# A two-batch attention and routed low-rank layer on eight cores: the first tiles' work placed ahead of the branches, and three transfers reordered

## What was changed

1. TensorE, ScalarE and VectorE do the work of slots 0 to 23 (norms, transposes and evictions of blocks 0 to 7, K jobs 0 to 7) ahead of the branch by place, in code common to all places. The branch now stands between slot 23 and slot 24. GpSimd and SyncE branch where they did.
2. The store of chunk 0's transposed rows no longer stands first on SyncE's queue. The queue waits until block 7 of x is in; after the second K store it waits for the last piece of Wk before the store of chunk 0; chunk 1's store moves behind the third K store.
3. The V bias is loaded before, not behind, the reload of chunk 1's transposed rows.

```diff
+FIRST = 24
...
 def prog_sync(E, P):
-            xnt_store(0)
+            E.wait_ge(s_x4[3], 16)
             for m in range(8):
                 k_store(m)
                 if m == 1:
+                    E.wait_ge(s_wk[7], 16)
+                    xnt_store(0)
+                if m == 2:
                     xnt_store(1)
                 if m == 5:
                     transposes(2)
...
-            xt_load(1)
             for i in range(3):
                 E.wait_ge(s_kst[i], 16 * len(range(i, nk, 3)))
             E.dma_start(out=rf(BVB_AT, D), in_=bv_i).then_inc(s_bv, 16)
+            xt_load(1)
...
-        def prog_tensor(E, P):
-            nch = len(P.chunks)
-            E.wait_ge(s_id, 16)
-
-            seen_w, seen_c = -1, set()
-            for s_, (kind, n, half) in enumerate(P.slots):
+        def k_slots(E, P, lo, hi):
+            before = [P.kord[n] for kind, n, _ in P.slots[:lo] if kind == "K"]
+            seen_w = max([kc // 2 for _, kc in before], default=-1)
+            seen_c = {c for c, _ in before}
+            for s_, (kind, n, half) in enumerate(P.slots[:hi]):
+                if s_ < lo:
+                    continue
...
+        def prog_tensor(E, P):
+            nch = len(P.chunks)
+            k_slots(E, P, FIRST, len(P.slots))
...
         @block.tensor
         def _(E):
+            E.wait_ge(s_id, 16)
+            k_slots(E, places[0], 0, FIRST)
             by_place(E, prog_tensor)
...
+        def row_stats(E, i):        # body of ln_stats before
...
+        def row_norm(E, i):         # body of ln_norm before
...
-            ln_stats(0)
-            for i in range(P.e):
-                if i < 7 and i != 3:
-                    ln_stats(i + 1)
-                ln_norm(i)
-                if i >= 7 or i == 3:
-                    ln_stats(i + 1)
+            ln_stats(8)
+            for i in range(8, P.e):
                 ln_norm(i)
+                ln_stats(i + 1)
...
         @block.vector
+            row_stats(E, 0)
+            for i in range(8):
+                if i < 7 and i != 3:
+                    row_stats(E, i + 1)
+                row_norm(E, i)
+                if i == 3:
+                    row_stats(E, 4)
             by_place(E, prog_vector)
...
         @block.scalar
         def _(E):
+            E.wait_ge(s_mset, 2)
+            row_rstd(E, 0)
+            k_evictions(E, places[0], 0, FIRST)
             by_place(E, prog_scalar)
```

More of the change, by code:

```diff
@@ L223, in build_nc @@
     places = [Place(p) for p in range(4)]
+    assert all(P.slots[:FIRST] == places[0].slots[:FIRST] for P in places)
+    assert places[0].slots[FIRST - 1] == ("T", 7, 1)
     with ExitStack() as ctx:
@@ L905, in _ @@
         def _(E):
+            E.wait_ge(s_id, 16)
+            k_slots(E, places[0], 0, FIRST)
             by_place(E, prog_tensor)
+        def row_stats(E, i):
+            b = i % 2
+            if 4 <= i < 8:
+                E.wait_ge(s_x4[i % 4], 16)
+            else:
+                E.wait_ge(s_x[i % 4], 16 * (i // 4) if i >= 8 else 16)
+            if i >= 2:
+                E.wait_ge(s_nrm, i - 1)
+            for k in range(4):
+                E.bn_stats(bst[:, b * 24 + k * 6: b * 24 + (k + 1) * 6],
+                           xs_of(i)[:, k * 512:(k + 1) * 512]).then_inc(s_bn, 1)
+            E.wait_ge(s_bn, 4 * (i + 1))
+            E.bn_aggr(mv[:, 2 * b: 2 * b + 2], bst[:, b * 24:(b + 1) * 24]).then_inc(s_mv, 1)
+        def row_norm(E, i):
+            b = i % 2
+            E.wait_ge(s_rstd, i + 1)
+            x = xs_of(i)
+            E.tensor_scalar(x, x, mv[:, 2 * b:2 * b + 1], rsd[:, b:b + 1],
+                            op0=ALU.subtract, op1=ALU.mult).then_inc(s_nrm, 1)
         def prog_vector(E, P):
@@ L913, in ln_stats @@
             def ln_stats(i):
[L914 to L927, removed]
-            def ln_norm(i):
[L930 to L934, removed]
-            ln_stats(0)
-            for i in range(P.e):
-                if i < 7 and i != 3:
-                    ln_stats(i + 1)
+                if i < nx:
+                    row_stats(E, i)
+            def ln_norm(i):
+                row_norm(E, i)
+            ln_stats(8)
+            for i in range(8, P.e):
                 ln_norm(i)
-                if i >= 7 or i == 3:
-                    ln_stats(i + 1)
+                ln_stats(i + 1)
             def v3(ap, n):
@@ L1117, in _, with row_rstd, k_evictions @@
                          ).then_inc(s_mset, 1)
-            by_place(E, prog_vector)
[L1121 to L1133, removed]
+            row_stats(E, 0)
+            for i in range(8):
+                if i < 7 and i != 3:
+                    row_stats(E, i + 1)
+                row_norm(E, i)
+                if i == 3:
+                    row_stats(E, 4)
+            by_place(E, prog_vector)
+        def row_rstd(E, i):
+            b = i % 2
+            E.wait_ge(s_mv, i + 1)
+            E.activation(out=lnv[:, b:b + 1], in_=mv[:, 2 * b + 1:2 * b + 2], func=AF.Ln,
+                         bias=cst[:, 1:2]).then_inc(s_ln, 1)
+            E.wait_ge(s_ln, i + 1)
+            E.activation(out=rsd[:, b:b + 1], in_=lnv[:, b:b + 1], func=AF.Exp, scale=-0.5
+                         ).then_inc(s_rstd, 1)
+        def k_evictions(E, P, lo, hi):
             acts = {4: [4], 5: [5], 6: [6], 7: [7]}
@@ L1139, in prog_scalar @@
                 acts.setdefault(first + 3 * (i % 4), []).append(i)
-            ln_act(0)
-            for s_, (kind, n, half) in enumerate(P.slots):
+            for s_, (kind, n, half) in enumerate(P.slots[:hi]):
+                if s_ < lo:
+                    continue
                 if kind == "T":
                     if n < 3 and half == 0:
-                        ln_act(n + 1)
+                        row_rstd(E, n + 1)
                     E.wait_ge(s_kmm, s_ + 1)
@@ L1153, in prog_scalar @@
                 for i in acts.get(n, []):
-                    ln_act(i)
+                    row_rstd(E, i)
                 m = n // 4
@@ L1162, in prog_scalar, with ln_act @@
                              bias=bks[:, kc:kc + 1]).then_inc(s_kev, 1)
+        def prog_scalar(E, P):
+            nch = len(P.chunks)
+            nx = P.e + P.nb
+            def ln_act(i):
+                row_rstd(E, i)
+            k_evictions(E, P, FIRST, len(P.slots))
             E.wait_ge(s_aw_mm, 1)
```

## The program it belongs to

```python
xn = _layernorm(x)                                  # x: (2, 8192, 2048) f32
q = (xn @ Wq + bq).reshape(b, h, t, dh)             # 16 heads of 128
k = (xn @ Wk + bk).reshape(b, t, h, dh).transpose(0, 2, 3, 1)
v = (xn @ Wv + bv).reshape(b, t, h, dh).transpose(0, 2, 1, 3)
weights = softmax(q @ k / sqrt(dh) + causal_mask)
attn = (weights @ v).transpose(0, 2, 1, 3).reshape(b, t, h * dh) @ Wo + bo
sc = xn @ Wr.T                                      # 32 experts of rank 16
m = top2_mask(sc); g = softmax(sc) * m; g = g / (g.sum(-1) + 1e-8)
ffn = einsum('bts,btsr,srh->bth', g, einsum('bth,shr->btsr', xn, U), V)
out = x + attn + ffn * (0.9 + 0.2 * (g @ sigmoid(attr @ Wa[0])))
```

## Where the time went without the edit

| | us |
|---|---|
| median of 3 runs | 3013.97 (3010.19 to 3158.72) |
| the profiled execution | 3008.5, span of its slowest core (core 3) 3006.9 |
| spans of cores 0 to 3 | 2946.2, 2983.6, 2987.1, 3006.9 |
| spans of cores 4 to 7 | 2937.4, 2981.6, 3003.6, 3004.3 |
| TensorE busy, core 3 | 2945.7 (98%) |
| mean granted clock, cores 3, 6, 7 | 0.997, 0.994, 0.996 |

### Profiler output for the unedited kernel

One profiled execution on the slowest core, in us unless ns is written; L12 is line 12 of the kernel. 1 busy time (PEld: TensorE's weight loads), 2 busy tenths in 40 slices (PEclk: granted clock), 3 DMA queues, 4 the chain that ended last, 5 costly groups with the idle time before them and its releaser, 6 DMA issues.

```text
span 3006.9 us, 51443 instructions; the slowest of 8 cores (2937.4 to 3006.9 us)
## 1 busy us (share of the span) xinstructions
PE 2945.7 (98%) x21884; PEld 1732.7 (58%) x21884; DVE 540.2 (18%) x1028; ACT 1123.1 (37%) x1098; POOL 61.4 (2%) x119
## 2 busy tenths in 40 slices
PE   5999999999999999999999999999999999999999
PEld 2444444444444444444444444488888888888844
DVE  3222222222111222222222221000000000000023
ACT  2222222222221000000000001399999999999900
POOL 1000000000000000000000000000000000000000
PEclk9999999999999999999999999999999999999999
DMA  9797978979975464332332222262242241131453
GB/s 168 159 196 156 168 167 162 152 182 159 174 144 135 98 147 113 87 103 71 95 95 84 92 65 106 65 233 80 96 137 79 90 130 65 67 124 66 69 150 111
DMA packets 288902, 363.99 MB, mean 121 GB/s; under 512 B 174545, under 2 KB 240274, under 8 KB 279698
## 3 DMA queue, kind: packets, MB, share of 16 engines
q1 hardware_dynamic: 267346, 271.24, 32.4%
q0 software_dynamic: 16560, 79.83, 16.6%
q10 hardware_dynamic: 4752, 9.44, 1.1%
HBM read 276.39 MB, written 121.96 MB: 132 GB/s over the span
## 4 chain that ended last, share of the span: by engine, by line
PE 91%; ACT 4%; DMA 3%; issue 1%; DVE 1%; SPq 0%; POOL 0%; ACTq 0%; another core or an unknown queue 0%; DVEq 0%; POOLq 0%
PE psa L767 29%; PE psa L728 22%; PE pso L874 12%; PE psa L850 12%; ACT rg L1208 4%; PE psa L894 4%; PE psa L801 4%; PE psf L728 4%; PE pso L728 4%; DMA w<-xb 2%; PE psa L898 1%; PE psf L834 1%; DMA kt_scr<-rg 1%; DMA rg<-o_scr 0%; SPq L577 0%
## 5 line engine op out<-in xcount | busy, mean ns | idle before, releaser
L767 PE MATMUL psa<-w,rg 128*128 128x512 bf16 x4096 | 886.4, 379 | 6.0 <-DVE rg L1019 6.0
L1208 ACT ACTIVATE rg<-psa 128x1536 bf16<-128x1536 f32 x646 | 880.3, 1453 | 30.7 <-PE psa L850 28.6
L767 PEld LDWEIGHTS psa<-w,rg 128*128 128x128 bf16 x4096 | 400.7, 98 | 489.9 <-issue 8.4
L728 PE MATMUL psa<-rg 128*128 128x512 bf16 x3104 | 676.9, 380 | 4.3 <-ACT rg L1146 4.3
L874 PE MATMUL pso<-rg 128*128 128x129 bf16 x7744 | 556.4, 220 | 3.2 <-DVE rg L1075 2.5
L850 PE MATMUL psa<-rg 128*128 128x128 bf16 (+2 forms) x4400 | 529.2, 260 | 2.4 <-ACT w L1198 1.3
L728 PEld LDWEIGHTS psa<-rg 128*128 128x128 bf16 x3104 | 303.8, 98 | 371.3 <-issue 7.0
L874 PEld LDWEIGHTS pso<-rg 128*128 128x128 bf16 x7744 | 484.4, 98 | 46.1 <-issue 17.0
L850 PEld LDWEIGHTS psa<-rg 128*128 128x128 bf16 x4400 | 340.0, 98 | 56.6 <-issue 3.8
L1160 ACT ACTIVATE rg<-psa,bks 128x512 bf16<-128x512 f32 x194 | 132.3, 687 | 502.6 <-PE psa L728 447.7
L1019 DVE TENSOR_TENSOR rg<-psa,rg 128x512 bf16<-128x512 f32 x256 | 176.8, 692 | 762.3 <-PE psa L767 661.6
(11 more groups left out here) (85 smaller groups left out, 505.7 us busy)
## 6 DMA issues: line engine op xcount, KB each, us to landing
v_scr<-rg SPq DMA_DIRECT2D x64, 516.0 KB, 3.9
rg<-v_scr SPq DMA_DIRECT2D x16, 2064.0 KB, 17.1
xnt_scr<-rg SPq DMA_DIRECT2D x16, 2048.0 KB, 15.2
kt_scr<-rg SPq DMA_DIRECT2D x64, 512.0 KB, 12.2
rg<-xnt_scr SPq DMA_DIRECT2D x16, 2048.0 KB, 11.3
rg<-kt_scr SPq DMA_DIRECT2D x16, 2048.0 KB, 10.5
rg<-xb POOLq DMA_DIRECT2D x60, 512.0 KB, 10.4
rg<-wk POOLq DMA_DIRECT2D x8, 1024.0 KB, 56.5
```

The lines of the kernel that those rows point to most:

```text
L728: mm = E.matmul(bank(s_ % 8, nblk * 128), w1_at(kt, kc), x[:, 0:nblk, kt, :], start=(kt == 0), stop=(kt == KT - 1))
L767: mm = E.matmul(bank(n % 6), x[:, k, kt, :], w2_at(kt, vc), start=(kt == 0), stop=(kt == KT - 1))
L1208: E.activation(out=rb(P.pt_at[t % 3], w), in_=psa[t % 2][:, 0:w], func=AF.Exp, bias=-C_SHIFT, scale=SCALE).then_inc(s_ex, 1)
```

## Forecast, written ahead of the run

TensorE was taken to bound the kernel, running K jobs on core 3 almost without a gap from 79.10 us. Stores -7, branch +4, V bias -6 gave -9 us, so about 3005 us, range 2993 to 3020.

## On the chip

Change in run time: +0.36%.

The kernel became a little slower: 3023.99 us as the median of 7 runs, against 3012.51 us before (7 runs); the ratio is 1.0036, 95% interval 1.0018 to 1.0053. The forecast was 3005 us, between 2993 and 3020. In the profiled execution place 3's cores, 3 and 7, ended at 3016.8 and 3022.4 us; before, at 3006.9 and 3004.3. Place 2's did not get longer: 2987.5 (2987.1) and 2992.5 (3003.6).

The account below looks back on a forecast made before the run.

Parts of the forecast that it names:

- I take 4 us of visible cost: TensorE's branch between slots 23 and 24, while Wk loads: 4 us of visible cost on core 3.
- The case that it named against itself: Far branch costs place 3 16 us visible, stores win 7 us, V bias nothing: kernel takes 3023 us; no chance given.
- That the code must be fetched: At VectorE's start the code had to be fetched too; core 2 got through within 8.59 us.
- The stores held: Chunk 0's row store held back: block 4 of x lands some 7 us sooner than 55.59 us, K job 8 starts 7 us sooner.
- The earlier start of VectorE wins nothing by itself: Place 3's first statistics start some 10 us sooner; alone no gain, since block 4 of x lands only near 55 us.
- The V bias: Its load waits only for the K stores, without 2 MB of rows beside it: most of the 6.0 us wait goes.

## Afterwards

### Why the prediction was wrong

**The main cause.** The change put TensorE's branch by place between slots 23 and 24, into the middle of its work. On place 3, whose cores end last, that branch stops TensorE for 20.3 us (core 3) and 18.5 us (core 7), where before it waited 2.8 us. With TensorE's branch alone put back to the start, all else of the change kept, the kernel took 2998.75 us instead of 3023.99; with place 3's code laid directly behind the common code, its cores waited 3.8 and 3.6 us. So this one part of the change turned a gain of about 15 us into a loss of about 11.

**The sum on core 3.** TensorE ends slot 23 at 65.67 us instead of 76.30, which is 10.6 us won. The wait in front of K job 8 is 20.33 us instead of 2.80, which is 17.5 us lost. K job 8 thus starts 6.9 us later, at 86.00 instead of 79.10 us. The first six K jobs behind the stop take 23.18 us instead of 20.88, which is 2.3 us, and the wait for transposes in front of K job 32 adds 1.6 us (1.74 against about 0.2). V starts 10.9 us later, at 946.6 instead of 935.7 us. The V bias wait gives back 2.0 us (4.0 against 6.0), and the core ends 9.9 us later, so that 1.0 us is lost somewhere behind. Core 7 ends 18.1 us later: its V starts 8.5 us later and its bias wait is 5.8 us shorter, but it waits 13.2 us instead of 1.5 for the transposed attention rows ahead of the output stage, and another 3.7 us are not traced. In the experiments, all with the same output stage, that wait was 3.6 to 11.8 us on place 3's cores; it varies from run to run, and what set it at 13.2 us here is left open.

**The step that failed: "I take 4 us of visible cost".** The prediction saw that TensorE would branch while Wk loads, and read from VectorE's start that place 3's branch might cost up to 18.96 us with 2.8 us hidden. It then took 4 us, on the ground that core 2 had come through within 8.59 us. The case that it named against itself, a visible cost of 16 us and a kernel of 3023 us, had the right price, but the range stopped at 3020; measured are 17.5 us on core 3 and 15.7 on core 7. That its 3023 us comes within 1 us of the measured 3023.99 is partly luck: it took 7 us for the stores, where slot 23 ended 10.6 us sooner, nothing for the bias, where 2.0 came, and nothing for the slower K jobs and the transposes, which cost 2.3 and 1.6. Core 2's 8.59 us was no price for a branch of TensorE. It was VectorE's, and much of it was the wait for x: in the changed kernel, with no branch ahead of it, VectorE on core 3 still starts only at 9.60 us, released by the load of x. Place 2's branch stopped TensorE for 16.7 us in the middle of the stage, and with TensorE branching at the start its first transpose on core 2 waited for issue until 17.3 us, past the norm that it needed (15.6 us). The price read from place 3 itself was at hand and was discounted for no reason in the rows.

**That the code must be fetched.** This held. With the last four pieces of Wk and what follows them held back, place 3 waited 10.4 and 10.9 us and places 1 and 2 waited 5.2 to 6.5 us; so in that one execution 8 to 10 us of place 3's wait went with the loads, and some 10 us remained. The wait follows where the code lies: 4.0, 14.9, 16.7 and 20.3 us for places 0 to 3 (no jump, one, one and two), and 3.8 us for place 3 with its code put first. Whether it is the distance or the number of jumps that counts, no run separates; with the loads held back it was 5.2 to 6.5 us for one jump and 10.4 to 10.9 us for two. The Trainium skill, page "Runtime: NRT & Kernel Launch", section "Instruction fetch mechanics", says that a taken branch to a target outside the current window of pages forces a DMA fetch of the target page before execution goes on. The traces agree: with the code of the places in the other order, three instruction packets pass on core 0, whose code is then last, while its TensorE stands still for 20.4 us, and none on core 3, whose code is then first. (In the changed kernel ten pass on core 3, but VectorE and ScalarE branch in the same stretch.) The page "Advanced Engine Details and Errata" of the Trainium skill, section "Control Flow Timing", gives about 51 ns for an unconditional branch; here the branch, over two levels, stopped TensorE on place 3 for 10.4 us and more, and the measurement decides.

**The stores held: right, and with the early start worth more than forecast.** Holding back the store of chunk 0's rows was to bring block 4 of x, and K job 8 with it, some 7 us forward. Block 4's statistics start 7.4 us sooner on core 3. The end of slot 23 came 10.6 us sooner, since block 5 was late as well before (its statistics waited 1.91 us for x) and K job 6 then took 5.04 us instead of 3.62. It needs both parts: slot 23 ended at 76.30 us before, at 75.38 us with the move alone (stores in their old order; that kernel took 3030.53 us), at 71.33 us with the stores held alone, since place 3's early K jobs then end only at 60.9 us, and at 65.67 us with both.

**The earlier start of VectorE wins nothing by itself: borne out, as far as measured.** Statistics on core 3 start at 9.60 instead of 20.44 us. With the stores in their old order slot 23 ended only 0.9 us sooner for the whole move. The kernel before with only the stores and the bias changed took 3000.13 us, and the change with TensorE branching first 2998.75 us; their intervals overlap.

**The V bias: the right way, three times too much on core 3.** 6 us were forecast, since the bias would no longer wait behind the reload of 2 MB of rows; 2.0 came on core 3 and 5.8 on core 7. The bias still waits for the last K store, and on core 3 that lands hardly sooner without the 2 MB beside it. The transfers in core 3's chain of waits show it (start, us to landing), first before, then after:

```profile
936.72 17.59 DMA kt_scr<-rg
954.47 7.32 DMA rg<-bv_bc
```
```profile
947.64 17.03 DMA kt_scr<-rg
964.83 5.88 DMA rg<-bv_bc
```

The last K store takes 0.56 us less and the bias itself 1.44 us less, 2.0 us together. What remains beside the store in this time are 2.10 MB of Wq, which were there before as well. In the experiments, all with the bias moved, this wait was 0.6 to 4.3 us on place 3's cores, so how much of it goes varies from run to run.

### What to carry to other kernels

A branch to far code is a cost on the engine that takes it, for code two jumps away 10 us here even with nearly idle DMA engines and 18 to 27 us with loaded ones. The place to pay it is where the engine waits for data anyway: at the start of the changed kernel TensorE waits 16 to 17 us for the first norm, and the jobs behind it wait once more for x; a branch there held its first transpose 8 us longer on core 3, until 25.5 us, and of these 8 us only 3.4 were left behind that second wait. If a branch must stand in the middle, lay the code of the slowest core's variant directly behind it; here that made up the loss (3012.26 us), but no gain over the kernel before can be told. When a branch is moved, price it for each engine on its own: ScalarE had slack at the same point (19.44 us of issue on core 3, with no wait of TensorE for it), TensorE had 2.8 us. VectorE's branch there showed no wait of TensorE either: from K job 8 to V core 3 took 856.5 us with TensorE alone put back, and 856.6 us before.

### What the runs showed of the hardware that was not expected

- The wait for a branch does not vanish with the traffic: with the loads held back (the store queue had 14.9% of the DMA engines' time, the instruction queues 6.3%), it was still 10.4 us for place 3, two jumps away, and 5.2 to 6.5 us for places 1 and 2.
- While TensorE stood still, its granted clock fell. Windows of core 3 of the changed kernel, columns us, PE busy, PEld, DVE, ACT and POOL busy, granted clock, DMA share, GB/s:

```profile
0.00:66.00 66.00, 40.19 (x256) 22.94 (x256) 27.78 (x53) 22.98 (x39) 11.44 (x25) 1.00 0.98 161
66.00:86.00 20.00, 0.00 (x0) 0.03 (x1) 0.00 (x0) 2.33 (x3) 0.00 (x0) 0.61 1.02 178
86.00:112.00 26.00, 26.00 (x110) 11.27 (x111) 6.20 (x11) 5.79 (x9) 0.00 (x0) 0.91 0.96 260
```

  The mean is 0.61 over the 20 us without work and 0.91 in the 26 us after, so TensorE resumes at the lower of its two levels, 1.2 GHz, and then goes to 2.4 GHz; the six K jobs took 2.3 us more for it. This stop thus cost 2.3 us more than its own length.
